# Local attention: half turns of q and k in one GpSimd operation, q's sine sum on GpSimd, the band in 64x64 tiles

### What does this kernel compute?

```python
def l2norm(t):
    return t / jnp.clip(jnp.linalg.norm(t, axis=-1, keepdims=True), 1e-12)
def rotate_half(x):
    x1, x2 = jnp.split(x, 2, axis=-1)
    return jnp.concatenate([-x2, x1], axis=-1)
...
q = l2norm(q) * qs
k = l2norm(k) * ksc
q = q * cos * scale + rotate_half(q) * sin * scale
k = k * cos / scale + rotate_half(k) * sin / scale
...
sim = jnp.einsum('bhwid,bhwjd->bhwij', bq, bk)       # windows of 64, each with the one before it
mask = (i < j) | (i > j + WINDOW) | (j == -1)
sim = jnp.where(mask, -jnp.finfo(sim.dtype).max, sim)
attn = jax.nn.softmax(sim, axis=-1)
out = jnp.einsum('bhwij,bhwjd->bhwid', attn, bv)
...
x = x + o @ wo
```

### What does the change do?

GpSimd's four multiplications by the sines (q and k, either half) become one over a view of five axes, with the axis of the halves reversed in one operand. A new GpSimd step, behind the inverse norms, adds the sine parts of q in place; TensorE waits for it and makes eight plain transposes in place of twelve matmuls. The constant of the band gets a second copy, rolled by 64 rows, and each of the two full-array band matmuls becomes two of 64x64 tiles: bank 0 takes the two diagonal quarters of the array, bank 1 the two others.

```diff
--- before.py
+++ after.py
@@ -57,7 +57,7 @@
 
 CB = {}
 _at = 0
-for _name, _n in (("ident", P), ("pick", 4 * P), ("three", P), ("band", P), ("bias", 4 * 3 * P)):
+for _name, _n in (("ident", P), ("pick", 4 * P), ("three", P), ("band", 2 * P), ("bias", 4 * 3 * P)):
     CB[_name] = slice(_at, _at + _n)
     _at += _n
 CB_COLS = _at
@@ -890,7 +890,7 @@
 
 WIDE_SEMS = ["tables_ready", "edge_ready", "zT_ready", "hT_ready",
              "qk_ready", "v_psum", "v_ready", "raw_ready", "square_ready", "cos_done", "turn_done", "norm2_ready",
-             "clip_done", "inv_norm_ready", "added", "rot_ready", "qkT_psum", "qkT_ready", "scores_ready",
+             "clip_done", "inv_norm_ready", "added", "q_added", "rot_ready", "qkT_psum", "qkT_ready", "scores_ready",
              "max_ready", "bias_ready", "exp_done", "first_inv_ready", "second_inv_ready", "first_divided",
              "second_divided", "probT_psum", "probT_ready", "pv_ready", "attT_ready", "out_ready", "z_done"]
 
@@ -915,7 +915,7 @@
 
         z_all, cf, cb = g["z"], g["cf"], g["cb"]
         ident, identb = cf[:, CF["ident"]], cb[:, CB["ident"]]
-        band = cb[:, CB["band"]]
+        band = cb[:, CB["band"]].rearrange("p (b k) -> p b k", b=2)
         IN = WH * WD
         wqkv, wo, qk_gain = g["w_qkv"][layer], g["w_o"][layer], g["w_gain"][layer]
         sb("space", [P, AT_WIDE // 4])
@@ -1087,14 +1087,11 @@
                 u = q % 2
                 wait(pool, "raw_ready", q)
                 wait(pool, "qkT_psum", q - 2)
-                for a in range(2):
-                    for t in range(2):
-                        half = lambda buf, t: buf[u][:, a * IN:(a + 1) * IN].rearrange(
-                            "p (h t r) -> p h t r", h=WH, t=2)[:, :, t, :]
-                        table = rot_s[:, a, t * WD // 2:(t + 1) * WD // 2].unsqueeze(1).broadcast_to(
-                            [P, WH, WD // 2])
-                        last = pool.tensor_tensor(half(half_turn, t), half(raw, 1 - t), table, ALU.mult)
-                last.then_inc(s["turn_done"], 1)
+                halves = lambda buf: buf[u][:, :].rearrange("p (a h t r) -> p a h t r", a=2, h=WH, t=2)
+                table = rot_s[:, :, :].rearrange("p a (t r) -> p a t r", t=2).unsqueeze(2).broadcast_to(
+                    [P, 2, WH, 2, WD // 2])
+                pool.tensor_tensor(halves(half_turn), halves(raw)[:, :, :, ::-1, :], table, ALU.mult).then_inc(
+                    s["turn_done"], 1)
 
             def divide_first(q):
                 u = q % 2
@@ -1112,6 +1109,13 @@
                 wait(pool, "exp_done", q - 2, 2, 2)
                 pool.tensor_tensor(inv_norm[u][:, :], clipped[u][:, :], g["minus_half"][:, 0:2 * WH],
                                    ALU.pow).then_inc(s["inv_norm_ready"], 1)
+
+            def add_sines_of_q(q):
+                u, of = q % 2, slice(0, IN)
+                wait(pool, "turn_done", q)
+                wait(pool, "cos_done", q)
+                pool.tensor_tensor(rot[u][:, of], rot[u][:, of], half_turn[u][:, of], ALU.add).then_inc(
+                    s["q_added"], 1)
 
             def slot(i):
                 if i == 0:
@@ -1122,6 +1126,7 @@
                     divide_first(i - 3)
                 if within(i - 1, NSEQ):
                     inverse_norms(i - 1)
+                    add_sines_of_q(i - 1)
 
             return slot
 
@@ -1236,13 +1241,8 @@
 
                 wait(pe, "qkT_ready", q - 1)
                 wait(pe, "probT_ready", q - 2)
-
-                for j in range(WH // 2):
-                    at = slice(j * P, (j + 1) * P)
-                    pe.matmul(turn_bank[:, at], rot[q % 2][:, at], ident, start=True, stop=False, is_transpose=True)
-                    pe.matmul(turn_bank[:, at], half_turn[q % 2][:, at], ident, start=False, stop=True,
-                              is_transpose=True)
-                for j in range(WH // 2, WH):
+                wait(pe, "q_added", q)
+                for j in range(WH):
                     last = pe.transpose(turn_bank[:, j * P:(j + 1) * P], rot[q % 2][:, j * P:(j + 1) * P], ident)
                 last.then_inc(s["qkT_psum"], 1)
 
@@ -1251,10 +1251,13 @@
                 wait(pe, "exp_done", q - 1, 2, 2)
                 if q == 0:
                     given_up(pe, ("exp_done", 4 * NSEQ), ("gated_ready", 3 * GROUPS))
+
                 for bank in range(2):
-                    pe.matmul(score_bank[:, 512 * bank:512 * bank + 512], identb,
-                              band.unsqueeze(1).broadcast_to([P, 4, P]), start=True, stop=False,
-                              skip_group_check=True)
+                    for i in range(2):
+                        src, dst = slice(64 * i, 64 * i + 64), slice(64 * ((i + bank) % 2), 64 * ((i + bank) % 2) + 64)
+                        pe.matmul(score_bank[dst, 512 * bank:512 * bank + 512], identb[src, src],
+                                  band[src, bank, :].unsqueeze(1).broadcast_to([64, 4, P]), start=True, stop=False,
+                                  skip_group_check=True)
                 for j in range(WH):
                     slot = 4 * (j % 2) + j // 2
                     h = slot_head(slot)
@@ -2032,7 +2035,7 @@
 
     i, j = np.arange(P)[:, None], np.arange(P)[None, :]
     band = np.where((i < j) | (i > j + 64), f(-2.0 ** 100), f(0))
-    cb[:, CB["band"]] = band
+    cb[:, CB["band"]] = np.concatenate([band, np.roll(band, -64, 0)], 1)
     cb[:, CB["pick"]] = np.repeat((dim[:, None] % 32 < ND) & (dim[:, None] % 4 == variant), P, 1)
     cb[[0, 32, 64], CB["three"]] = 1
```

### Where does the old version spend its time?

One profiled execution on the slowest core, in us unless ns is written; L12 is line 12 of the kernel. 1 busy time (PEld: TensorE's weight loads), 2 busy tenths in 40 slices (PEclk: granted clock), 3 DMA queues, 4 the chain that ended last, 5 costly groups with the idle time before them and its releaser, 6 DMA issues. The chain is left out here.

```text
span 1461.2 us, 42155 instructions
## 1 busy us (share of the span) xinstructions
PE 1356.1 (93%) x16630; PEld 954.7 (65%) x16630; DVE 1056.6 (72%) x2489; ACT 943.8 (65%) x2498; POOL 687.7 (47%) x841
## 2 busy tenths in 40 slices
PE   2999999879999998797999999969989999989999
PEld 2677777547777776464677777745556666657776
DVE  3788887668888887574788888857646667656665
ACT  1455555468888887334888888843456776755533
POOL 3555455279888886114788888822112111100000
PEclk9999999999999999899999999989989999999999
DMA  8200000000000000000000000002200000000000
GB/s 238 61 3 4 4 3 3 3 1 3 6 6 5 6 5 5 4 1 1 1 5 5 5 5 5 5 7 59 58 2 2 3 3 3 2 3 8 16 15 22
DMA packets 36260, 21.88 MB, mean 15 GB/s; under 512 B 13101, under 2 KB 35042, under 8 KB 35810
## 3 DMA queue, kind: packets, MB, share of 16 engines
q1 hardware_dynamic: 36066, 19.19, 5.0%
HBM read 12.91 MB, written 2.10 MB: 10 GB/s over the span
## 5 line engine op out<-in xcount | busy, mean ns | idle before, releaser
L1167 ACT ACTIVATE w_prob_l<-w_score_bank_l,w_bias_l,w_inv_norm_l 128x128 f32<-128x128 f32 x512 | 226.0, 471 | 5.6 <-DVE w_bias_l L1029 5.5
L1096 POOL TENSOR_TENSOR w_half_turn_l<-w_raw_l,w_rot_s_l 128x256 f32<-128x256 f32 x256 | 204.2, 827 | 42.7 <-ACT w_raw_l L1139 42.7
L1113 POOL TENSOR_TENSOR w_inv_norm_l<-w_clipped_l,minus_half 128x16 f32<-128x16 f32 x64 | 204.3, 3192 | 5.8 <-ACT w_prob_l L1167 0.6
L1025 DVE TENSOR_REDUCE w_negmax_l<-w_score_bank_l 128x8 f32<-128x1024 f32 x64 | 78.3, 1224 | 78.4 <-PE w_score_bank_l L1262 78.4
L1219 PE MATMUL w_qk_bank_l<-w_qkv,w_hT_l 128*128 128x512 f32 x256 | 124.3, 609 | 10.8 <-DVE w_rot_l L1004 7.2
L318 DVE TENSOR_REDUCE n_negmax<-n_q_low 128x8 f32<-128x1024 f32 x64 | 78.3, 1223 | 49.5 <-PE n_q_low L746 49.3
L1167 ACT ACTIVATION_READ_ACCUMULATOR w_prob_l<-w_score_bank_l,w_bias_l,w_inv_norm_l 128x1 f32 x512 | 112.4, 219 | 0.0
L337 DVE RECIPROCAL n_inv_sum<-n_y_bank 128x128 f32<-128x128 f32 x64 | 61.2, 957 | 68.3 <-PE n_y_bank L828 67.0
L1690 DVE SCALAR_TENSOR_TENSOR x_all<-x_y,x_weight,x_all 128x128 f32<-128x128 f32 x256 | 72.0, 344 | 44.8 <-PE x_y L1800 44.4
L588 ACT ACTIVATE n_prob<-n_q_low 128x512 f32<-128x512 f32 x128 | 72.7, 594 | 45.5 <-PE n_q_bank L806 45.5
L1102 POOL TENSOR_TENSOR w_prob_l<-w_prob_l,w_inv_sum_l 128x512 f32<-128x512 f32 x64 | 67.0, 1046 | 67.7 <-DVE w_inv_sum_l L1036 67.7
(11 more groups left out here) (229 smaller groups left out, 4079.7 us busy)
## 6 DMA issues: line engine op xcount, KB each, us to landing
x_all<-in_x SPq DMA_DIRECT2D x4, 512.0 KB, 7.1
ctx_all<-in_ctx SPq DMA_DIRECT2D x4, 512.0 KB, 7.1
mask<-in_mask SPq DMA_DIRECT2D x4, 512.0 KB, 6.8
out<-x_all SPq DMA_DIRECT2D x8, 256.0 KB, 2.3
before<-z_all SPq DMA_DIRECT2D x16, 127.0 KB
w_qkv<-in_L_ffn_wqkv SPq DMA_DIRECT2D x2, 768.0 KB
e_w<-in_L_ffn_w SPq DMA_DIRECT2D x2, 512.0 KB
mask<-neg_mask SPq DMA_DIRECT2D x2, 512.0 KB, 5.3
```

The lines of the kernel that those rows point to most:

```text
L1025: dve.tensor_reduce(negmax[u][:, :], score_bank[:, :].rearrange("p (h k) -> p h k", h=WH), AX.X, ALU.max, negate=True).then_inc(s["max_rea ...
L1096: last = pool.tensor_tensor(half(half_turn, t), half(raw, 1 - t), table, ALU.mult)
L1113: pool.tensor_tensor(inv_norm[u][:, :], clipped[u][:, :], g["minus_half"][:, 0:2 * WH], ALU.pow).then_inc(s["inv_norm_ready"], 1)
L1167: last = act.activation(prob[u][:, slot, :], score_bank[:, slot * P:(slot + 1) * P], ACT.Exp, scale=inv_norm[u][:, head:head + 1], bias=bi ...
```

### How fast was the old version?

| | |
|---|---|
| measured time, median | 1459.64 us |
| the profiled execution's own time | 1462.97 us |
| its span in the trace | 1461.2 us |
| TensorE / VectorE / ScalarE / GpSimd busy, share of the span | 93% / 72% / 65% / 47% |
| one slot of a local attention (weight load of the band at 440.51 us and at 449.31 us) | 8.80 us |
| the same four engines busy in the 40 us from 440 us on | 39.54 / 33.65 / 35.39 / 35.42 us |
| granted TensorE clock in those 40 us | 1.00 |

### Faster or slower?

The kernel now needs 0.75% more time.

The changed kernel takes 1473.42 us (median of 4, 1472.27 to 1475.22) beside 1460.46 us of the kernel before (median of 4): a ratio of 1.0075, 95% interval 1.0053 to 1.0097. (The ratios of this document are those recorded for runs timed in turn; the two medians divided give 1.0089, inside the interval.) The profiled execution's own time is 1472.27 us.

What follows compares the result with a forecast made beforehand. The prediction took a loop through ScalarE, with TensorE nearly always busy, as the bound. The band's 0.13 us over some 62 slots gave 8 us, transposes nothing, GpSimd fitting the slot: 1452 us, 8 times in 10 between 1441 and 1463.

Steps and rivals of the forecast that it cites:

- The sum of GpSimd's work: Local-attention slot: GpSimd's power, single multiplication, division, clipping and new addition take 7.0 to 8.3 us, within 8.67 us.
- a loop through ScalarE and TensorE: Local-attention slots of 8.80 us: band, scores, probability transposes, exponentials and ScalarE's copy of q and k set the pace.
- 0.13 us a slot for the 64x64 band: Band in the ScalarE loop: four tiles stream in about half the time; over some 62 steady slots 8 us.
- Taking four transposes from TensorE: Half turns behind v, off the ScalarE loop: 0.44 us of TensorE removed, counted as nothing because the band awaits the copy.
- The way in which it could end slower: GpSimd: single multiplication takes 3.34 us, slot some 8.95 us, kernel 1469 us; chance of slower 0.19.

### Why was the prediction wrong?

It foretold 1452 us with a range of 1441 to 1463, faster; the kernel took 1473.42 us, 0.75% more than before by the recorded ratio.

**The main cause.** GpSimd's queue became full in every slot of the local attention, and the slot grew with it from 8.80 to 8.94 us; 64 slots times 0.14 us are about 9.0 of the 9.3 us by which the traced span grew. The new addition is what filled it. It brought its own 1.27 us, and it brought waits: GpSimd's own work is 7.76 us a slot, and about 1.1 us more are waits inside its operations behind VectorE operations with two SBUF operands, which GpSimd had held up before. With a power over 6 columns of 1.32 us in the addition's place, as long but with little traffic, and with TensorE's four transposes back, the kernel took 1453.23 us (ratio 0.9936) and the slots were 8.69 and 8.52 us. So it was not the addition's time but its hold on SBUF that made the difference between faster and slower.

**The sum of GpSimd's work.** The prediction added up power, multiplication, division, clipping and addition to 7.0 to 8.3 us, inside a slot of 8.67. This step failed. Measured were 8.88 us: the addition was taken at 1.04 us, the length of the division, and took 1.27; the multiplication was put between 1.5 and 2.8 us and took 2.82, of it 2.35 of its own and the rest a wait for VectorE's normalisation; the clipping was taken at 0.20 us and took 0.52, a wait for VectorE's division. These three terms make up the 0.57 us above the upper end (8.31 before rounding). That the queue then sets the slot one to one was shown from both sides: with four multiplications again and the addition kept, the queue grew by 0.41 us and the slot from 8.94 to 9.36 (1497.97 us); with the power over 14 of its 16 columns, 0.32 us shorter, the first layer's slot fell to 8.62 us. In that run the second layer settled at 9.97 us and the kernel took 1497.16 us, so the rule holds only while the order in which the operations meet stays.

**What bounded the kernel before.** The prediction saw a loop through ScalarE and TensorE and took 0.13 us a slot for the 64x64 band. This failed too. With the band alone on the kernel before, the time stayed (ratio 0.9996, 0.9976 to 1.0015) and the slot was 8.80 us again; TensorE waited the gain away for VectorE. The loop without a gap was VectorE's work from the bias product (8 elements, for the exponentials) to the norms, GpSimd's clipping and power, and the first half-turn multiplication, which held up the next bias product. It is read from the rows of that run, and one run bears it out: with the single multiplication added to the 64x64 band, and nothing else, the bias product took 1.96 us in place of 0.48 and the slot 10.27 us in place of 8.80, longer by the same 1.47 us. The profile before had the sign: the bias product took 0.39 us, 0.17 where nothing is in its way. TensorE was idle only about 0.1 us a slot (busy 39.54 of 40 us), so its waits and ScalarE's looked like the cause.

**What was right.** Taking four transposes from TensorE was counted as nothing. In the changed kernel GpSimd set the slot and TensorE waited 0.35 us ahead of its transposes, so nothing was gained by them there. That is not so in general: with them back and the power in the addition's place, the second layer ran at 8.52 us a slot with TensorE busy all the time. The four tiles do overlap: the first score's load came 0.34 us behind the band in place of 0.52. The way in which it could end slower named the right engine, and its 8.95 us a slot is close to the 8.94 measured; this was luck. It put the single multiplication at 3.34 us, which took 2.82, and left out 0.23 us of the addition and 0.32 us of the clipping; the errors cancelled.

**What it left out altogether.** That a GpSimd operation and a VectorE operation with two SBUF operands exclude each other. The normalisation of k took 0.68 us alone, 0.84 beside four multiplications, 1.57 behind the addition and, in the run with the addition ahead of the division, 2.77 behind the single multiplication; copies and reductions beside the same operations kept their 1.2 us, and the two products from PSUM their 1.27 us. The Trainium skill says this on its page "SBUF — State Buffer", section "SBUF: two separate sides": the port pair that GpSimd and VectorE share is an exclusive lock held for the whole instruction, taken by a VectorE operation with two SBUF inputs against a GpSimd operation that reads SBUF. These traces agree for the multiplications, the addition and the divisions. They differ for the power: VectorE's addition for k, begun 0.38 us into a power of 3.23 us in the kernel before, took its usual 0.70 us, and the normalisation, begun 0.13 us into the power of 1.32 us, took 0.69 us.

**One long operation in place of four.** The single multiplication saves GpSimd's own time (2.35 us in place of four times about 0.72) and makes the hold longer. With q's sum back on TensorE and the rest of the change kept, it stood in front of the bias product; the slot was 10.27 us and the kernel took 1548.01 us, 6.0% more than before, although GpSimd idled a third of the time. In the changed kernel the bias product fell under the power and took 0.17 us, and so the damage was small. The two halves of GpSimd's change thus do not add up. With the 64x64 band in all four, the slot was 8.80 us with neither, 9.36 with the addition alone, 10.27 with the single multiplication alone, and 8.94 with both. Moving the addition ahead of the division, with the same operations, cost 7.4% against the kernel before (1571.79 us).

**Open.** What decides which repeating pattern a stage falls into stays open: the kernel with the power over 14 columns had two, 8.62 and 9.97 us a slot, in its two layers.

### What carries over to other kernels?

Before moving elementwise work to GpSimd, list the VectorE operations that read two SBUF operands in the same slot and see which of them will stand at the same time: each of the two may wait for the whole of the other. A short operation that takes twice its usual time in a profile, without a wait shown before it, can be such a place, and may be a link of the loop that sets the pace. Joining several GpSimd operations into one can save time of their own but closes the gaps in which VectorE got through; splitting and order can matter more than the sum of the work.

### What did the runs show of the hardware?

- Order alone, with the same operations on GpSimd, moved the kernel from 1473.42 to 1571.79 us.
- Of GpSimd and VectorE, the one that waits for SBUF goes next: behind a held-up VectorE operation GpSimd's following operation waits in turn (multiplication 2.82 us, 0.47 more than alone), so the two alternate.
- On GpSimd a power of 16 columns took 2.91 us and a multiplication of 1024 elements, in runs of 32 with one axis reversed, 2.35 us; powers hardly held VectorE up (its addition took 0.70 us beside one of 16 columns, its normalisation 0.69 beside one of 6).
- Four 64x64 band products on the four quarters of the array went in 0.41 us as shown, but began 0.20 us behind a full-array transpose where the full-array band began 0.11 us behind it: half of the gain of 0.18 us went into the later start. That the change of tile is its reason is likely, but no run tests it.
